# A 128-step recurrence at the end of a transformer kernel: one stacked matmul a step, output rows made inside the scan, filler matmuls between steps

**Trace summary.** How to read it: one execution, slowest core, us unless ns; L and a number is a source line. 1 busy time by engine, 2 the same in 40 slices (tenths; PEclk the granted TensorE clock), 3 DMA queues, 4 the chain that set the end, 5 groups by cost and what they waited for, 6 DMA issues and landing times.

```text
span 2721.0 us, 32500 instructions
## 1 busy us (share of the span) xinstructions
PE 2321.0 (85%) x11161; PEld 1613.0 (59%) x11161; DVE 1502.9 (55%) x3998; ACT 1168.8 (43%) x4001; POOL 340.7 (13%) x349
## 2 busy tenths in 40 slices
PE   5887988898888988898889888998889888865898
PEld 3555655666565665565556656566556555543596
DVE  4554666565756666566656674666656665233212
ACT  3452635364544645363536454454536353210221
POOL 0002011101112011201110111101120121012000
PEclk9988999999999999999999998999999999566555
DMA  5000000000000000000000000000000000000001
GB/s 152 1 1 13 1 1 1 13 2 1 1 1 13 1 1 1 13 1 1 1 13 1 1 1 1 13 1 1 1 5 1 1 1 1 0 0 0 1 0 31
DMA packets 24511, 19.75 MB, mean 7 GB/s; under 512 B 1699, under 2 KB 22182, under 8 KB 24358
## 3 DMA queue, kind: packets, MB, share of 16 engines
q1 hardware_dynamic: 24358, 17.78, 2.3%
HBM read 15.68 MB, written 2.10 MB: 7 GB/s over the span
## 4 chain that ended last, share of the span: by engine, by line
PE 65%; DVE 21%; ACT 7%; issue 4%; POOL 3%; SPq 0%; DMA 0%; POOLq 0%; DVEq 0%
PE ps L646 13%; PE ps L654 8%; PE ps L787 7%; PE ps L689 7%; PE ps L712 6%; PE ps L770 4%; PE ps L780 4%; DVE tok L1158 3%; PE ps L700 3%; ACT probs L977 3%; DVE keys L1225 2%; PE ps L939 2%; PE ps L642 2%; DVE stats L1145 2%; POOL kx L563 2%
## 5 line engine op out<-in xcount | busy, mean ns | idle before, releaser
L977 ACT ACTIVATE probs<-ps,neg_max 128x128 f32<-128x128 f32 x1024 | 361.8, 366 | 419.4 <-DVE neg_max L1138 412.6
L977 ACT ACTIVATE s_probs<-ps,s_max 128x128 f32<-128x128 f32 x768 | 218.8, 367 | 274.0 <-DVE s_max L1138 273.9
L689 PE MATMUL ps<-keys,queries 128*128 128x256 f32 x1024 | 281.3, 398 | 28.4 <-ACT queries L971 28.4
L712 PE MATMUL ps<-probsT,values 128*128 128x256 f32 x1024 | 277.8, 395 | 3.7 <-ACT headsT L1011 2.7
L787 PE MATMUL ps<-kx,qT 32*128 32x512 f32 (+1 forms) x384 | 244.5, 720 | 33.5 <-POOL kx L563 33.5
L1138 DVE TENSOR_REDUCE neg_max<-ps 128x4 f32<-128x512 f32 x256 | 176.4, 689 | 162.7 <-PE ps L692 161.4
L1138 DVE TENSOR_REDUCE s_max<-ps 128x4 f32<-128x512 f32 x192 | 132.5, 690 | 235.7 <-PE ps L787 233.5
L689 PEld LDWEIGHTS ps<-keys,queries 128*128 128x128 f32 x1024 | 187.4, 195 | 119.6 <-ACT queries L971 42.4
L540 POOL TENSOR_TENSOR rstd<-var_eps,minus_half 128x4 f32<-128x4 f32 x88 | 90.3, 1026 | 1235.3 <-DVE var_eps L1151 1234.6
L1145 DVE BATCH_NORM_STATS2 stats<-ps 128x6 f32<-128x128 f32 x352 | 78.2, 284 | 299.4 <-PE ps L654 295.6
L712 PEld LDWEIGHTS ps<-probsT,values 128*128 128x128 f32 x1024 | 178.8, 194 | 67.3 <-issue 25.1
(11 more groups left out here) (211 smaller groups left out, 4088.9 us busy)
## 6 DMA issues: line engine op xcount, KB each, us to landing
x_in<-in_x SPq DMA_DIRECT2D x8, 256.0 KB, 3.0
c_in<-in_ctx SPq DMA_DIRECT2D x8, 256.0 KB, 3.3
skip_in<-in_mask_BxS_ik SPq DMA_DIRECT2D x8, 256.0 KB, 3.1
out<-x_all SPq DMA_DIRECT2D x8, 256.0 KB, 2.3
valid_in<-in_mask_BxS_bf SPq DMA_DIRECT2D x8, 64.0 KB, 3.4
w_qkv_sa<-in_L_xattn_sa_wq SPq DMA_DIRECT2D x1, 512.0 KB
w_qkv_sa<-in_L_xattn_sa_wk SPq DMA_DIRECT2D x1, 512.0 KB
w_qkv_sa<-in_L_xattn_sa_wv SPq DMA_DIRECT2D x1, 512.0 KB
```

The lines of the kernel that those rows point to most:

```text
L689: mm(bank(MAIN, item)[:, n * 256:n * 256 + 256], queries[:, c % 2, at], keys[:, c % 2, :, at], start=(n == 0), stop=False, skip_group_chec ...
L712: last = mm(bank(MAIN, item)[:, n * 256:n * 256 + 256], values[:, c // 4, b0 + n, (c % 4) * 128:(c % 4) * 128 + 128], probsT[:, u % 2, n * ...
L977: last = A(dst[:, u % dst.shape[1], h * 128:h * 128 + 128], bank(st, (tag, "s", u))[:, h * 128:h * 128 + 128], ACT.Exp, bias=src_max[:, u ...
```

**Starting point.**

| | us |
|---|---|
| median of three runs | 2710.94 |
| the profiled execution, its own time | 2722.7 |
| its span | 2721.0 |
| TensorE matmul busy (share of span) | 2321.0 (85%) |
| VectorE busy | 1502.9 (55%) |
| ScalarE busy | 1168.8 (43%) |
| mean granted TensorE clock | 0.903 |

**Task.**

```python
# u[t] = (W_in' norm(z))[t] @ Bmat           64 values for each token t
# h[0] = u[0];  h[t] = silu(h[t-1] @ A) + u[t]   (the kernel's form: p[t] = silu((p[t-1] + u[t-1]) A), p[0] = 0)
# out[t] = x2[t] + h[t] @ Cmat               x2: the residual, 128 values for each token
```

**Modification.** The states and u are stacked in one tile of 128 partitions (states 0 to 63, u 64 to 127), and A is loaded twice, so that one fp32 matmul with 128 x 128 weights gives A(p + u). VectorE does nothing in the scan's steps. Every fourth step a matmul makes 128 output rows (4 tokens x 32 batch rows) of the states with Cmat, also stacked twice, and the step behind it adds the turned residual in PSUM. VectorE copies four such blocks at a time to SBUF, and the queue stores them in four transfers, while the scan runs on; the last group has one block. In the other steps TensorE gets a bf16 matmul of 512 columns (256 in the step with the residual) into a bank that nobody reads. The loops are written out. x2 is kept as (feature, token, batch), so that its writes are strided.

```diff
+FINAL_STEPS = 4
+FINAL_BLOCKS = T // FINAL_STEPS
+FINAL_GROUPS = [(n, 4) for n in range(0, FINAL_BLOCKS - 4, 4)] + [(FINAL_BLOCKS - 4, 3), (FINAL_BLOCKS - 1, 1)]
...
-        x2_all = sb("x2_all", [128, B * T])
-        u_all = sb("u_all", [NS, T, B])
+        x2_all = sb("x2_all", [128, T, B])
+        scan_in = sb("scan_in", [2 * NS, T, B])
+        u_all = scan_in[NS:2 * NS, :, :]
+        states = scan_in[0:NS, :, :]
...
# store queue
-            o = out.rearrange("b t e -> t b e")
-            for g in range(GROUPS):
-                sp.wait_ge(fin_copy, g + 1)
-                sp.dma_start(o[:, g * G:g * G + G, :],
-                             x2_all[:, g * GT:g * GT + GT].rearrange("p (g e) -> p g e", g=G)).then_inc(stored, 16)
+            o = out.rearrange("b (k s) e -> s b k e", s=FINAL_STEPS)
+            for n, (first, blocks) in enumerate(FINAL_GROUPS):
+                sp.wait_ge(fin_copy, n + 1)
+                rows = fin_rows[:, first // 4, (first % 4) * E:(first % 4 + blocks) * E].rearrange("p (k e) -> p k e", e=E)
+                for s in range(FINAL_STEPS):
+                    sp.dma_start(o[s, :, first:first + blocks, :], rows[s * B:s * B + B, :, :]).then_inc(stored, 16)
...
# TensorE: the two matmuls a step, the loops and the output loop go; in their place
+            aT = turned[:, TURN["L3_xattn_A", 0], :]
+            def scan_step(k):
+                if k > 1:
+                    pe.wait_ge(scan_silu, k - 1)
+                mm(ps[:, k % 2, 0:B], aT, scan_in[:, k - 1, :], start=True, stop=True).then_inc(scan_mm, 1)
+            def final_rows(x, j):
+                return x[:, j * FINAL_STEPS:(j + 1) * FINAL_STEPS, :].rearrange("p t b -> p (t b)")
...
+            def final_states(j):
+                n, dst = final_bank(j)
+                if j == FINAL_GROUPS[n][0] and n >= 2:
+                    pe.wait_ge(fin_copy, n - 1)
+                mm(dst, final_rows(scan_in, j), w_c[:, :], start=True, stop=False)
+            def final_residual(j):
+                n, dst = final_bank(j)
+                last = mm(dst, final_rows(x2_all, j), ident[:, :], start=False, stop=True, is_transpose=True)
+                if j == sum(FINAL_GROUPS[n]) - 1:
+                    last.then_inc(fin_mm, 1)
+            def keep_busy(width):
+                mm(ps[:, 5, 0:width], ident_h[:, :], mask_ca[:, :, :].rearrange("p g t -> p (g t)")[:, 0:width],
+                   start=True, stop=True)
+            for k in range(1, T):
+                scan_step(k)
+                if k >= FINAL_STEPS and k % FINAL_STEPS == 0:
+                    final_states(k // FINAL_STEPS - 1)
+                elif k >= FINAL_STEPS and k % FINAL_STEPS == 1:
+                    final_residual(k // FINAL_STEPS - 1)
+                    keep_busy(256)
+                else:
+                    keep_busy(512)
+            pe.wait_ge(scan_silu, T - 1)
+            final_states(FINAL_BLOCKS - 1)
+            final_residual(FINAL_BLOCKS - 1)
...
# ScalarE
-                act.wait_ge(scan_mm, t + k)
-                if k > 2:
-                    act.wait_ge(scan_add, t + (k - 2))
-                A(state[:, k % 2, :], ps[0:NS, k % 2, 0:B], ACT.Silu).then_inc(scan_silu, 1)
+            for k in range(1, T):
+                act.wait_ge(scan_mm, k)
+                A(states[:, k, :], ps[0:NS, k % 2, 0:B], ACT.Silu).then_inc(scan_silu, 1)
...
# VectorE: the adds of the scan and of the output loop go; in their place
+            for n, (first, blocks) in enumerate(FINAL_GROUPS):
+                dve.wait_ge(fin_mm, n + 1)
+                V.tensor_copy(fin_rows[:, first // 4, (first % 4) * E:(first % 4 + blocks) * E],
+                              ps[:, 2 + n % 2, 0:blocks * E]).then_inc(fin_copy, 1)
```

More of the change, by code:

```diff
@@ L217 @@
 SETUP_VSTEPS = 18
-SCAN_UNROLL = 16
+FINAL_STEPS = 4
+FINAL_BLOCKS = T // FINAL_STEPS
+FINAL_GROUPS = [(n, 4) for n in range(0, FINAL_BLOCKS - 4, 4)] + [(FINAL_BLOCKS - 4, 3), (FINAL_BLOCKS - 1, 1)]
 class Pass:
@@ L276, in build_program @@
         turned = sb("turned", [128, len(TURNED), 128])
-        w_b = sb("w_b", [128, NS])
-        w_c = sb("w_c", [NS, E])
+        w_b = sb("w_b", [128, 2 * NS])
+        w_c = sb("w_c", [2 * NS, E])
         col_all = sb("col_all", [128, NCOLS])
@@ L344, in build_program @@
         expn = [kx[:, 2, :], kx[:, 3, :]]
-        fin_sum = cT, c_side
+        fin_rows = headsT
         l2h = kx[:, 0:2, :]
@@ L348, in build_program @@
         zT = kx[:, 0, :]
-        x2_all = sb("x2_all", [128, B * T])
-        u_all = sb("u_all", [NS, T, B])
-        prog_in = x2_all[:, 0:B * NP].rearrange("p (b n) -> p b n", b=B)
+        x2_all = sb("x2_all", [128, T, B])
+        scan_in = sb("scan_in", [2 * NS, T, B])
+        u_all = scan_in[NS:2 * NS, :, :]
+        states = scan_in[0:NS, :, :]
+        prog_in = x2_all[:, 0:NP, :].rearrange("p t b -> p (t b)").rearrange("p (b n) -> p b n", b=B)
         mod = sb("mod", [128, B])
-        state = sb("state", [NS, 2, B])
-        prog_mean = state[:, 0, :]
+        prog_mean = sb("prog_mean", [NP, B])[:, :]
         loaded_first = sem("loaded_first")
@@ L383, in build_program @@
         scan_silu = sem("scan_silu")
-        scan_add = sem("scan_add")
         fin_mm = sem("fin_mm")
-        fin_add = sem("fin_add")
-        fin_turn = sem("fin_turn")
         fin_copy = sem("fin_copy")
@@ L470, in _ @@
                 load(loaded_rest, n_rest, w_l2f2[b][:, :, :], I[f"L2_xattn_{c}_w2"].rearrange("(c p) n -> p c n", p=128))
-            load(loaded_rest, n_rest, w_b[:, :], I["L3_xattn_Bmat"])
-            load(loaded_rest, n_rest, w_c[:, :], I["L3_xattn_Cmat"])
+            load(loaded_rest, n_rest, w_b[:, NS:2 * NS], I["L3_xattn_Bmat"])
+            for half in range(2):
+                load(loaded_rest, n_rest, w_c[half * NS:half * NS + NS, :], I["L3_xattn_Cmat"])
             for k, (c, r, w, r0) in enumerate(TURNED):
-                load(loaded_rest, n_rest, kx[0:r, k // 4, (k % 4) * 128:(k % 4) * 128 + w], I[c][r0:r0 + r, :])
+                for at in range(0, w, I[c].shape[1]):
+                    load(loaded_rest, n_rest, kx[0:r, k // 4, (k % 4) * 128 + at:(k % 4) * 128 + at + I[c].shape[1]],
+                         I[c][r0:r0 + r, :])
             load(loaded_rest, n_rest, prog_in, I["ctxb_2048x64"].rearrange("b t n -> t b n"))
@@ L485, in _ @@
                 load_skip(g)
-            o = out.rearrange("b t e -> t b e")
-            for g in range(GROUPS):
-                sp.wait_ge(fin_copy, g + 1)
-                sp.dma_start(o[:, g * G:g * G + G, :],
-                             x2_all[:, g * GT:g * GT + GT].rearrange("p (g e) -> p g e", g=G)).then_inc(stored, 16)
-            sp.wait_ge(stored, 16 * GROUPS)
+            o = out.rearrange("b (k s) e -> s b k e", s=FINAL_STEPS)
[4 more added lines that the diff above has]
+                    sp.dma_start(o[s, :, first:first + blocks, :], rows[s * B:s * B + B, :, :]).then_inc(stored, 16)
+            sp.wait_ge(stored, 16 * FINAL_STEPS * len(FINAL_GROUPS))
         @block.gpsimd
@@ L529, in _ @@
             link(P.memset(l3v[:, :, :, D3:D3 + 1], 1.0))
+            link(P.memset(w_b[:, 0:NS], 0.0))
+            link(P.memset(states[:, 0, :], 0.0))
             n_const[0] = step[0]
@@ new lines, in scan_step, with final_bank @@
+            def scan_step(k):
[4 more added lines that the diff above has]
+                return x[:, j * FINAL_STEPS:(j + 1) * FINAL_STEPS, :].rearrange("p t b -> p (t b)")
+            def final_bank(j):
+                n = max(n for n, (first, _) in enumerate(FINAL_GROUPS) if first <= j)
+                at = (j - FINAL_GROUPS[n][0]) * E
+                return n, ps[:, 2 + n % 2, at:at + E]
@@ L1073, in _ @@
             passes(act, main, side, None)
-            def scan_step(t, k):
-                act.wait_ge(scan_mm, t + k)
-                if k > 2:
-                    act.wait_ge(scan_add, t + (k - 2))
-                A(state[:, k % 2, :], ps[0:NS, k % 2, 0:B], ACT.Silu).then_inc(scan_silu, 1)
[L1081 to L1085, removed]
+            for k in range(1, T):
+                act.wait_ge(scan_mm, k)
+                A(states[:, k, :], ps[0:NS, k % 2, 0:B], ACT.Silu).then_inc(scan_silu, 1)
         @block.vector
@@ L1119, in setup_side @@
                                                          ps[0:c, 5 + k // 4, (k % 4) * 128:(k % 4) * 128 + r]))
-                V.memset(turned[0:NS, TURN["L3_xattn_A", 0], NS:128], 0.0).then_inc(setup_emptied, 1)
+                V.memset(turned[:, TURN["L3_xattn_A", 0], NS:128], 0.0).then_inc(setup_emptied, 1)
                 yield
@@ L1373, in group @@
                     return slice(i.g * n, i.g * n + n)
-                link(i, side_step, V.tensor_tensor(x2_all[:, group(GT)].rearrange("p (g t) -> p g t", g=G),
+                link(i, side_step, V.tensor_tensor(x2_all[:, :, group(G)].rearrange("p t g -> p g t"),
```

(2 more changed lines are left out.)

**Outcome.** Run time stayed within half a per cent, down by 0.25%.

| | before | after |
|---|---|---|
| median, us (12 runs each, same chip) | 2710.11 (2706.89 to 2714.22) | 2703.57 (2698.59 to 2709.98) |
| ratio, 95% interval | | 0.9975 [0.9968, 0.9983] |
| traced execution: its own time, span, us | 2722.7, 2721.0 | 2704.2, 2702.5 |
| seven interleaved passes, first hand-over to last, us | 2066.6 | 2076.8 |
| scan, start of the first silu to start of the last, us a step (126 steps) | 0.923 | 0.913 |

The kernel became 6.5 us faster, a quarter of a per cent. The forecast was 2660 us with a lower end of 2645 and an upper end of 2700.

The account below looks back on a forecast made before the run. The prediction took the scan as a latency chain, 0.92 us from silu to silu at clock 0.50, with the output loop behind it. 2711 - 26 - 29 + 2 = 2658; it predicted 2660 us, 2645 to 2700.

Parts of the forecast that it names:

- the 29 us that were forecast from it: Scan: at 2.4 GHz the two weight loads halve, steps average 0.70 us, 127 steps take 89 us, 29 less.
- The output loop moved into the scan for 26 us less: Behind the last scan step: one block's matmuls, a short copy and a store, about 5 us for 31; nearly certain.
- I take the high clock as likelier: Scan: the filler, with 128 rows and 512 columns, brings the clock to 2.4 GHz; chance 0.6.
- the price that the forecast put on the clock: Scan at 2.4 GHz: weight loads save about 0.25 us a step, step some 0.67, average 0.70, 29 us less.
- Fillers and output blocks stretch the mean step to about 0.97: Scan, if the clock stays low: 123 us, 5 more, and a time of about 2690 us.
- the forecast's way to a slower kernel: Scan at 0.50: each filler, about 0.45 us, delays the next matmul in full; 57 us more, 2742; slower 0.05.
- the case of the low clock: Scan: the clock stays low, mean step about 0.97 us, scan 123 us, 5 more; time about 2690 us.
- The strided writes of x2 may cost the streams before up to 2 us: Streams ahead of the scan: writing x2 strided adds up to 2 us.
- The sum: Whole kernel, likeliest case: 2711 - 26 (output loop) - 29 (clock) + 2 (x2 writes) = 2658 us.
- The step on the clock: Scan: the filler was taken as likelier to bring the clock to 2.4 GHz, 29 us less; chance 0.6.

**Why the prediction was wrong.**

The main cause: the clock stays at 0.50 in the scan, because one filler a step does not raise it, so the 29 us that were forecast from it did not come. The change gains 26 us behind the scan and 1 in it, and it loses 10 to 14 us ahead of it, because one write of VectorE became 0.36 us longer and the interleaved passes with it.

- The output loop moved into the scan for 26 us less: right. From the last silu to the end it was 31.2 us before and is 4.9 after, and the output blocks inside the scan lengthen no step: 0.91 us with one and without.

- "I take the high clock as likelier": this is the step that cost most. The argument was that the filler uses all 128 rows and 512 columns. It set a stretch at 0.50, said to be busy "mostly on matmuls of 32 or 64 rows", against dense bursts on all 128 rows in a stretch that gets 0.64 (0.68 after the change). The rows of that first stretch, 2360 to 2400 us before, do not say so:

```profile
L787 PE MATMUL ps<-kx,qT 32*128 32x512 f32 x15 | 15.5, 1130 | 0.0
L770 PE MATMUL ps<-l1v,s_probsT 128*128 128x9 f32 x64 | 15.0, 365 | 0.0
L780 PE MATMUL ps<-ident,s_probs 128*128 128x128 f32 x32 | 8.9, 435 | 1.2 <-ACT s_probs L977 0.5
```

  Matmuls of 32 rows make 15.5 us of it, and those of all 128 rows 23.9 (they overlap in part), so the use of all rows did not tell the two stretches apart. The scan after the change, in which every matmul uses 128 rows, has 0.50 from end to end. The same kernel with the fillers taken out has the same step and the same clock. With every filler issued twice the clock rose to 1.00 some 9 us into the scan, a step fell from 0.913 to 0.69 us, and the kernel took 2678.07 us, 25.6 less than without fillers on the same chip. So the price that the forecast put on the clock was right (0.67 a step, 0.70 on average; 29 us), and its failing was to take one filler for enough without any row that showed such a thing. The Trainium skill's page "TensorE: Matmul & The Clock Gate", Part 1, says that the half clock is the default and that activity releases it. The runs agree in this: the only levels in the scan are 0.50 and 1.00, and doubled fillers release it. But a busy share read from the records is no measure of that: in a second trace of the kernel before, the scan has TensorE busy 116.25 of 116.28 us at 0.50.

- "Fillers and output blocks stretch the mean step to about 0.97" if the clock stays low: wrong, the step is 0.913. The filler runs during the silu and during the next step's weight loads, which start as soon as the silu has ended; nor did it stand in full before the next step's matmul, which was the forecast's way to a slower kernel. Without that error the case of the low clock, put at 2690 us, would have been 5 us further down, so it does not explain the miss.

- "The strided writes of x2 may cost the streams before up to 2 us": mis-sized, the second step that failed. Three traces have x2 contiguous, two of the unchanged kernel and one of the changed kernel with that write put back; their seven passes take 2066.6, 2059.7 and 2070.3 us, 2065.5 on average. The five traces with x2 strided have 2076.8 to 2079.4, on average 2077.7. That is 12 us, where the write itself accounts for 2.5. Timed, the strided write alone, put into the kernel before, cost some 14 us (ratio 1.0051, 1.0031 to 1.0070); taken out of the changed kernel it gave a time 10 us under that of the changed kernel without fillers on the same chip (2693.82 against 2703.69). The write is the cause, and the time is lost at the half clock. VectorE, ScalarE and GpSimd are as busy as ever in passes of all lengths, while TensorE is busy 257 us in a pass of 293.56, 259 in one of 296.50 and 263 in one of 299.46: the same matmuls, more of them at the half clock. By the clock records of the traces the seven passes stand at 0.50 for 105, 126 and 129 us with x2 contiguous and for 139 to 144 us with x2 strided, and from the shortest (2059.7 us, 105 at 0.50) to the longest (2079.4 us, 144) they take half a microsecond more for each microsecond more at 0.50. In the window from 120 to 140 us of a pass the clock is 1.00 in a pass of 293.56 us of the kernel before,

```profile
1542.57:1562.57 20.00, 16.40 (x114) 13.39 (x113) 7.07 (x30) 2.55 (x5) 3.78 (x4) 1.00 0.00 1
```

  and 0.91 in one of 296.50 of the kernel after:

```profile
1546.32:1566.32 20.00, 17.73 (x111) 13.82 (x109) 5.38 (x26) 2.55 (x5) 2.77 (x3) 0.91 0.00 1
```

  The x2 write stands 3 us before the end of a pass, so some 120 us ahead of this place, and does not hold it up; what it may move is the moment at which each pass comes to such places. That this shift is what lets the clock fall there is argued from the pattern, not shown.

- The sum: 26 less in the tail, 1 less in the scan and 12 more in the passes is 15 less. The changed kernel without fillers measured 14.7 less by its ratio (0.9946, 0.9930 to 0.9962, of 2716.89) on one chip; the change itself measured 6.5 less on another. The remaining 8 us seem to belong to the kernel before, whose median is 2710.1 on that chip and 2716.9 and 2713.0 on the two others, while the changed kernel took 2703.57 us there and, without fillers, 2703.69 us on the one at 2716.9. The passes of the kernel before can fall into lengths of 293.56 again and again, as four of seven do in one trace; seven such passes are 2055 us, 10 below the average of the traces. That it does so on that chip is not shown: the first trace of before is of an execution of 2722.7 us, longer than any of that chip's twelve runs (at most 2714.22). So this part stays open.

- The range: with the clock low and the step unchanged the forecast's own terms give 2711 - 26 + 2 = 2687, and with 12 us for the passes 2697, both under the upper end of 2700. The step on the clock took the time from near 2660 to near 2690, the passes 10 us on, and the last 7 us, which took it out of the range, are part of what stays open.

**What to carry to other kernels.**

Work that waits behind a serial chain can move into the chain's idle engine time without lengthening a step, if it is shorter than the wait: 26 us came from that here, and it was safe to forecast. A filler is worth its place only if it brings the clock up, and that has to be seen in the granted clock: with one filler a step the clock stayed at 0.50, with two it went to 1.00 and a step of the chain became a quarter shorter (0.913 to 0.69 us). A change of layout made for the end of a program is paid wherever that tile is written, and in a stream near the full clock a write 0.36 us longer cost 1 to 2 us a pass.

**What was not expected of the hardware.**

Whether a single filler holds the full clock seems to differ from one execution to the next. With fillers doubled for the first 31 steps and single behind them, the traced execution kept the full clock for 12 us of single fillers and then fell to 0.50, while two of four executions of the same program had the mean clock (0.924) and nearly the time (2680.12 and 2681.88 us) of the kernel with all of them doubled (2678.07, on another chip). That it held in those two is read from clock and time, without a trace of them.

Passes of the same instructions differ by up to 5 us in one execution. In one of the kernel before, four passes in a row took 293.55 to 293.58 us, at a mean clock of 0.98, and the one ahead of them 297.34, at 0.96; after the change 294.9, 296.5 and 299.4 come in turn. So the same program with one slightly longer instruction settles into other lengths, and a trace of one execution is no sure base for a difference of 10 us in 2700.
